# A transformer kernel: last feed-forward rounding by blocks in the bridge, mask of the first attention by key tiles, first keys by SyncE, later switch between heads

**Profile.** The page is one execution under the profiler, slowest core; times in us unless marked ns, Lnnn a source line. Parts: engine busy times, 40 slices in busy tenths (PEclk is TensorE's granted clock), DMA queues, the critical chain, the costliest instruction groups (busy, mean ns, idle before and its releaser), DMA issues. The chain is left out here.

```text
span 3109.5 us, 97407 instructions
## 1 busy us (share of the span) xinstructions
PE 2680.8 (86%) x39178; PEld 1504.6 (48%) x39178; DVE 2207.0 (71%) x4429; ACT 1925.6 (62%) x3633; POOL 237.1 (8%) x499
## 2 busy tenths in 40 slices
PE   6699999968999999849177999998589999998395
PEld 3367777642444444334053566665224444443384
DVE  3778888648999999254945899982589999992213
ACT  5266666652788887734742677775527878887112
POOL 2000000021000000000001100000220000000202
PEclk9699999996999999969687999999769999999598
DMA  3462222122121111100003322220221211110243
GB/s 112 98 191 61 77 64 65 63 89 47 39 52 43 39 39 44 50 1 0 0 26 87 103 64 64 64 54 1 79 73 43 53 39 39 39 48 2 86 141 125
DMA packets 120695, 186.56 MB, mean 60 GB/s; under 512 B 32469, under 2 KB 89846, under 8 KB 120330
## 3 DMA queue, kind: packets, MB, share of 16 engines
q1 hardware_dynamic: 113226, 158.83, 18.7%
q10 hardware_dynamic: 5568, 18.02, 2.0%
q0 software_dynamic: 1536, 4.20, 0.4%
HBM read 147.90 MB, written 32.24 MB: 58 GB/s over the span
## 5 line engine op out<-in xcount | busy, mean ns | idle before, releaser
L877 ACT ACTIVATE x0a_probs<-x0a_scores 128x512 f32<-128x512 f32 (+1 forms) x832 | 438.6, 599 | 153.0 <-PE x0a_scores L750 150.1
L877 ACT ACTIVATE x1a_probs<-x1a_scores 128x512 f32<-128x512 f32 (+1 forms) x832 | 438.5, 599 | 152.9 <-PE x1a_scores L750 149.9
L930 DVE TENSOR_REDUCE x0a_max_part<-x0a_ring 128x1 f32<-128x512 f32 x768 | 481.8, 684 | 41.3 <-PE x0a_ring L734 24.4
L930 DVE TENSOR_REDUCE x1a_max_part<-x1a_ring 128x1 f32<-128x512 f32 x768 | 481.6, 684 | 41.5 <-PE x1a_ring L734 24.7
L877 ACT ACTIVATE c_mask<-a0a_scores 128x512 f32<-128x512 f32 (+3 forms) x640 | 322.3, 535 | 190.7 <-PE a0a_scores L758 129.1
L877 ACT ACTIVATE a1a_probs<-a1a_scores 128x512 f32<-128x512 f32 (+3 forms) x640 | 311.4, 535 | 131.7 <-PE a1a_scores L763 77.9
L734 PE MATMUL x1a_ring<-x1a_k_max,x1a_q_max 97*32 97x512 bf16 (+1 forms) x4096 | 343.5, 350 | 29.9 <-DMA x1a_k_max<-x_key_row 29.3
L734 PE MATMUL x0a_ring<-x0a_k_max,x0a_q_max 96*32 96x512 bf16 (+1 forms) x4096 | 343.3, 351 | 19.4 <-DMA x0a_k_max<-kx_parts 18.9
L750 PE MATMUL a0a_scores<-a0a_q_exp,a0a_k_exp 99*32 99x512 bf16 (+3 forms) x2560 | 352.3, 351 | 5.9 <-DMA a0a_q_exp<-a0a_max_row 4.6
L734 PE MATMUL a0a_ring<-a0a_k_max,a0a_q_max 96*32 96x512 bf16 (+3 forms) x2560 | 321.1, 370 | 19.4 <-DMA a0a_band_m<-band_lines 16.1
L750 PE MATMUL x1a_scores<-x1a_q_exp,x1a_k_exp 100*32 100x512 bf16 (+1 forms) x3264 | 322.7, 382 | 9.2 <-DMA x1a_q_exp<-x1a_max_row 4.7
(11 more groups left out here) (360 smaller groups left out, 4052.4 us busy)
## 6 DMA issues: line engine op xcount, KB each, us to landing
e1x_w<-in_L_ffn_W_dram SPq DMA_DIRECT2D x16, 1024.0 KB, 8.2
c_mask<-in_mask_1x1xSxS_ff_dram ACTq DMA_DIRECT2D x4, 3202.0 KB, 22.5
q_parts<-a_parts SPq DMA_DIRECT2D x48, 128.0 KB, 1.8
k_parts<-a_parts SPq DMA_DIRECT2D x48, 128.0 KB, 1.8
a0a_q_max<-q_parts SPq DMA_DIRECT2D x16, 192.0 KB, 3.1
a0a_q_max<-q_parts SPq DMA_DIRECT2D x48, 64.0 KB, 2.9
a0a_q_exp<-q_parts SPq DMA_DIRECT2D x16, 192.0 KB
a0a_q_exp<-q_parts SPq DMA_DIRECT2D x48, 64.0 KB
```

What stands on the lines that cost most here:

```text
L877: act.activation(probs[(b * NG + g) % 2][kt - kts[0]][0:rows, lo:hi], scores[score_bank(n, b)][0:rows, lo - base:hi - base], ACT.Exp).then ...
L930: dve.tensor_reduce(max_part[:, at, c:c + 1], bank[:, 0:w], op=ALU.max, axis=AX.X).then_inc(emptied, 1)
```

**Old kernel.**

| | before |
|---|---|
| time, median of 3 | 3118.04 us (3115.76 to 3118.65) |
| profiled execution, its time | 3111.27 us |
| profiled execution, its span | 3109.5 us |
| TensorE busy | 2680.8 us, 86% |
| VectorE busy | 2207.0 us, 71% |
| ScalarE busy | 1925.6 us, 62% |
| mean granted TensorE clock | 0.911 of full speed |

**Task.**

```python
def act_qdq(x):
    qmax = 2.0 ** (ACT_BITS - 1) - 1.0
    scale = jnp.maximum(jnp.max(jnp.abs(x)) / qmax, 1e-12)
    return jnp.clip(jnp.round(x / scale), -qmax - 1.0, qmax) * scale
...
x = act_qdq(x)
up = act_qdq(x @ lpbq_dequant(w_up).T)
gate = act_qdq(x @ lpbq_dequant(w_gate).T)
sig = fixed_qdq_u16(jax.nn.sigmoid(gate))
gate = act_qdq(gate * sig)
o = act_qdq(gate * up)                      # the last rounding
return o @ lpbq_dequant(w_down).T
...
x = _layernorm(x + _L0_attn_ref(...), axis=-1)    # causal, with relative bias
x = _layernorm(x + _L0_xattn_ref(...), axis=-1)   # dense mask 2048 x 1601
x = _layernorm(x + _L0_ffn_ref(...), axis=-1)
x = _layernorm(x + _L1_attn_ref(...), axis=-1)    # causal
x = _layernorm(x + _L1_xattn_ref(...), axis=-1)
x = _layernorm(x + _L1_ffn_ref(...), axis=-1)     # routed experts
```

**Modification.** Four things. The last rounding of the feed-forward part leaves its stage; the bridge behind it gets the scale cells and rounds `hidden` by blocks of 512 tokens, three blocks ahead of the first product's close and the fourth behind it, and TensorE waits for each block. `SWITCH` of the causal attentions goes from key tile 4 to key tile 6, and with it the tile behind which the maxima are turned from 6 to 8; `split` goes from 23 to 16 of 40 units. The mask of the first attention comes in 12 transfers of one tile, one behind each of heads 1 to 12, from a ScalarE program written out for all heads instead of looped. The keys of head 0 are issued by SyncE behind its queries, in all four attentions, instead of by ScalarE beside them.

```diff
@@ def bridge
+        if rounding is not None:
+            order = [("round", 0), ("round", 1), ("round", 2), ("close", 0), ("round", 3)] + order[1:]
...
+                    if rounding is not None:
+                        pe.wait_ge(rounded, g + 1)
                     for pair in range(TB // 2 if KF else 0):
...
+                def raise_(g):
+                    tokens = hidden[:, :, g * BANK:(g + 1) * BANK]
+                    act.activation(tokens, tokens, ACT.Identity, bias=rounding[2], scale=rounding[0]).then_inc(raised, 1)
...
+                def lower(g):
+                    tokens = hidden[:, :, g * BANK:(g + 1) * BANK]
+                    dve.wait_ge(raised, g + 1)
+                    dve.tensor_scalar(tokens, tokens, MAGIC, rounding[1], ALU.subtract, ALU.mult).then_inc(rounded, 1)
@@ def attention
-    SWITCH = 4 if causal else 8
+    SWITCH = 6 if causal else 8
     TURN = SWITCH + 2
...
                     side(sp, q_exp[b], q_dram, (0, 1, 0), head_in[b], h)
-                    if known(h) > 0:
-                        side(sp, k_exp[b], k_dram, (1, 2, 2), head_in[b], h)
+                    side(sp, k_exp[b], k_dram, (1, 2, 2), head_in[b], h)
...
                     side(sp, q_max[b], q_dram, (0, 1, 0), max_in[b], h)
-                    if known(h) > 0:
-                        side(sp, k_max[b], k_dram, (1, 2, 2), max_in[b], h)
+                    side(sp, k_max[b], k_dram, (1, 2, 2), max_in[b], h)
...
-                def body_and_loads(act, h, pair, b):
-                    body(act, h, pair, b)
-                    if known(h, b) == 1:
-                        for to, what, sem in beside:
-                            act.dma_start(to, what).then_inc(sem, 16)
-
-                side(act, k_max[0], k_dram, (1, 2, 2), max_in[0], 0)
-                side(act, k_exp[0], k_dram, (1, 2, 2), head_in[0], 0)
-                per_head(body_and_loads)(act)
+                if beside:
+                    for h in range(H):
+                        body(act, h, h // 2, h % 2)
+                        for to, what, sem in beside[h - 1:h] if h >= 1 else ():
+                            act.dma_start(to, what).then_inc(sem, 16)
+                else:
+                    per_head(body)(act)
@@ def quantised_ffn
-                act.wait_ge(cells, 3 * (O + 1))
-                for f in range(F0T):
-                    add_magic(O, f, gate[:, f, :], gate[:, f, :])
...
                 scales(O, F0T)
-                for f in range(F0T):
-                    take_magic(O, f, gate[:, f, :])
@@ the calls
-                          beside=[(mask_sb[:, 4 * n:4 * n + 4, :], mask_rows[:, 4 * n:4 * n + 4, :], mask_in[n])
-                                  for n in range(3)], group=1,
+                          beside=[(mask_sb[:, t, :], mask_rows[:, t, :], mask_in[t // 4]) for t in range(12)],
...
-                   ready=[(a1_in, 16 * len(a1_loads))])
+                   ready=[(a1_in, 16 * len(a1_loads))],
+                   rounding=(q_inv[:, 4:5], q_scale[:, 4:5], magic_cell[:, 0:1]))
```

More of the change, by code:

```diff
@@ L83, in bridge @@
            affine=None, jobs=(), v_job=None, scan=None, looks=(), flag=None, arrive=None, ready=(), free_ready=(),
-           quarter=None, aside=None, early=(), beside=(), ring=4, eps=LN_EPS):
+           quarter=None, aside=None, early=(), beside=(), ring=4, eps=LN_EPS, rounding=None):
     NB = T // BANK
@@ L193, in bridge @@
         stored = [m.sem(f"stored{b}") for b in range(R)]
+        raised, rounded = m.sem("raised"), m.sem("rounded")
         scanned, own_in, spread, flagged = (m.sem(n) for n in ("scanned", "own_in", "spread", "flagged"))
@@ L332, in _ @@
                 for kind, n in order:
+                    if kind == "round":
+                        raise_(n)
                     if kind == "close" and o_tok is not None:
@@ L396, in _ @@
                 for kind, n in order:
-                    if kind == "close":
+                    if kind == "round":
+                        lower(n)
+                    elif kind == "close":
                         close(n)
@@ L1347, in _, with quantised_ffn @@
                                    ACT.Copy).then_inc(kept, 1)
-def quantised_ffn(nc, tag, x_tok, x_fm, wg, wu, gate, magic_cell):
+def quantised_ffn(nc, tag, x_tok, x_fm, wg, wu, gate, scale, inv, magic_cell):
     X, G, U, HID, O = range(5)
@@ L1364, in quantised_ffn @@
         wide = m.sb("wide", [P, 5])
-        scale = m.sb("scale", [P, 5])
-        inv = m.sb("inv", [P, 5])
         ps = [m.ps(f"ps{b}", [P, BANK]) for b in range(4)]
@@ L2042, in decoder @@
                           band_rows=band_rows_of, ident_bf=eye_bf,
-                          scan=([(mask_of(t), mask_in[t // 4], 16) for t in range(12)], largest),
+                          scan=([(mask_of(t), mask_in[t // 4], 64) for t in range(12)], largest),
                           early=x0_loads + [(x0bo[:, :], row_everywhere(a["L0_xattn_bo"]), bo_in)],
-                          beside=[(mask_sb[:, 4 * n:4 * n + 4, :], mask_rows[:, 4 * n:4 * n + 4, :], mask_in[n])
-                                  for n in range(3)], group=1,
+                          beside=[(mask_sb[:, t, :], mask_rows[:, t, :], mask_in[t // 4]) for t in range(12)],
                           lent=[[mask_sb[:, 12 + 2 * b:14 + 2 * b, :].rearrange("p t n -> p (t n)")[:, 0:T]]
@@ L2071, in decoder @@
             gate = m.sb("gate", [P, F0T, T])
+            q_scale, q_inv = m.sb("q_scale", [P, 5]), m.sb("q_inv", [P, 5])
             w = [m.sb(f"w{n}", [P, FT, D]) for n in range(3)]
@@ L2096, in decoder @@
                     dequantise(nc, "f0d", [(raw[0], wg, F0, D), (raw[1], wu, F0, D), (raw[2], wd, D, F0)], eye)
-                quantised_ffn(nc, "f0q", x_tok, fm_spare, wg, wu, gate, magic_cell)
+                quantised_ffn(nc, "f0q", x_tok, fm_spare, wg, wu, gate, q_scale, q_inv, magic_cell)
             bridge(nc, "a1", x_tok, eye, fm_spare, hidden=gate, w=wd,
```

**Outcome.** Run time went down by 0.81%.

The changed kernel takes 3092.45 us (median of 4, 3089.54 to 3092.76) against 3116.9 us before: ratio 0.9919, 95% interval 0.9902 to 0.9936, or about 25 us less (20 to 31). The forecast was 3101 us, 17 less: the right direction, the size too small by nearly a third, the measured time at the very lower edge of the stated range of 3092 to 3111.

The account below looks back on a forecast made before the run. TensorE was taken to set the pace or wait at all four places. Rounding minus 7.8, mask minus 7, switch minus 4.6 and keys plus 2 sum to minus 17.4 us: predicted 3101 us, range 3092 to 3111.

Parts of the forecast that it names:

- the term for the keys: Start of four attentions: four SyncE issues at some 0.45 us delay each by 1.8 us, less competes; plus 2 us in all.
- Rounding by blocks: Bridge behind the feed-forward part: first product needs one 512-token block, waiting 5.8 us instead of 13.7; minus 7.8 us.
- Mask: First attention: 9.6 MB burst costs TensorE 162 matmuls, 7.2 us; one 0.8 MB tile per head should starve nothing; minus 7.
- Switch: Both causal attentions: seven prologue units move to the steady part, 0.18 us each instead of 0.51; minus 2.3 us twice, 4.6.

**Why the prediction had the direction and undershot the size.**

The measured gain of about 25 us has no single source. By the stages of the traces it is: 6 us from the mask, 5 from the rounding, 3 from the later switch, 6 from the keys of the first head, 20 in all. For the remaining 5 the traces offer the clock: the kernel before typically takes some 6 us more than the execution whose trace was read, and a second trace shows that time lost in its bridges. That the changed kernel is spared it isn't shown. The step that failed is the term for the keys: the forecast priced the four issues that now stand in front of each attention's start, wrote that less would compete with them, and gave that no number. Plus 2 us was forecast, minus 6 measured, a miss of 8, as large as the undershoot. The other three terms, 19 us in the forecast, brought 14 to 15. That the total missed by no more than it did is in part luck, since this shortfall and the unexplained rest cancel.

- **Keys on SyncE behind the queries.** The forecast took the price of the issues, four at 0.45 us in front of every start, and put plus 2. The issues cost just that: in the second causal attention the keys go out 1.9 us behind the queries. But before, with ScalarE issuing the keys on a second queue while SyncE issued the queries, the 64 KB transfers of head 0 took 5.0 us (queries) and 5.6 us (keys) to land there, and the DMA engines moved 180 GB/s at a share of 1.05; with one queue in series a transfer lands in some 3 us and the engines move 207 GB/s at a share of 0.81. Counted from the first query issue, the first maximum product came 5.8 us sooner in the four starts of the changed kernel together, and with this part alone 6.2 us sooner (3108.4 us against 3117.1). Taking only the keys that the scores need off the second queue changed the time by nothing measurable (ratio 0.9998); holding back all that the first product doesn't need brought 3.3 us in the four starts. So about half is competition by transfers that could wait, and the other half is left when the two queues bring only what is needed. Whether that half comes of two queues taking turns or of something in ScalarE's queue isn't settled; that the queries on SyncE's own queue still landed in 5.0 us instead of 2.8 speaks for the first.
- The Trainium skill, "DMA: Bandwidth & Descriptors", section "Issuing engines are not separate DMA queues", says that transfers started by different engines run on the same 16 DMA engines and interleave, so that a second issuer only saves issue time. The traces agree that they interleave (in the second causal attention of before the eight transfers for head 0 land in turn, one of SyncE's and one of ScalarE's, from 3.6 to 7.6 us behind the first issue) and go further: here the second queue lost 0.8 to 1.8 us at each start.
- **Rounding by blocks.** Forecast minus 7.8. The wait it was about, from the last scale cell to the bridge's first product, went from 13.7 to 5.25 us, minus 8.5, and the blocks' prices were right (ScalarE 8.62 us for three, VectorE 1.82 each). Not foreseen: the bridge itself grew by 3.6 us. 0.7 of it is in its first 96 products (23.78 us instead of 23.03). Most of the rest goes with the clock, which fell to 1.2 GHz behind an idle gap of 3.2 us near the bridge's end (mean of the 10 us behind it 0.70 instead of 1.00), in both kernels that have this rounding and in none of the seven traces without it. Net 5 us. Why the same gap costs the clock in one order of work and not in the other isn't shown.
- **Mask.** Forecast minus 7, from 162 matmuls missing in the 40 us of the burst. With the mask alone in 12 single tiles the first attention got shorter by 9.7 us, of them 8.6 in the two heads where the burst stood: the burst had starved TensorE as the missing matmuls said. Its longest stall there, 3.66 us, ends at a product that waits for no semaphore, and the transfers of the instruction queue, some 4 to 7 us apart elsewhere in that attention, are up to 10.7 us apart. In the full change 3.3 us came back in five of the heads during which a tile comes in; 2.3 us of TensorE's idle time there are put down to no wait but to the issue of instructions. With the mask alone there was none of it. Net 6, near the forecast.
- **Switch.** Forecast minus 4.6. The prologues (the maxima worked off ahead of the first score) shrank by 3.9 and 3.8 us, a little more than priced. A moved unit, four matmuls into one bank, was priced at 0.18 us in the steady part, 1.3 us for seven. That price was right or too high: the one head that gets the seven moved units is longer by 1.3 us in the first attention and 0.8 in the second. What the forecast had at nothing is that the switch also moves the units of all other heads to other score steps. That cost nothing to be seen in the first attention and 2.8 us in the second, 0.2 a head over thirteen heads (26.0 us instead of 25.8) with as many units in each as before; no wait names a cause. Altogether the second attention's heads took 3.1 us more than in the first trace of before (a slightly shorter first head gives some back). Net 3.2.
- **The base.** The trace that the forecast rested on is of an execution of 3111 us, in which the bridge to the first cross-attention kept 2.4 GHz up to its last products (97.4 us). A second trace of the same kernel, 3118 us, has 101.9 us there and 2.5 more in the bridge to the second cross-attention. The changed kernel, traced once, has 98.7 us in the first of them and 124.6 in the second, against 126.6 and 129.1 before. Part of the measured gain may lie there; one trace of a kernel can't show it.
- **Open.** Each part alone made the kernel faster by 8, 12, 10 and 10 us, 40 in sum, where the whole brought 25 and the stages of those four traces account for 6, 10, 3 and 5. Every single part gained 2 to 7 us beyond its own stages. The kernel before varies between 3110 and 3120 us from run to run, and between its two traces the difference is in the bridges, where the clock falls; so part of this may be which falls an execution meets, but why any of four unrelated edits should shift that isn't settled.

**What to carry to other kernels.**

A transfer that a start waits for is priced by its landing, not by its issue: where a second queue brings data at the same time, look at the time from issue to landing and at the GB/s for the DMA share, and try the needed transfers in series on one queue first. A burst that is long off the critical path can still starve the supply of instructions; count matmuls per window beside the steady pace to size it, and look whether the stalls end at instructions that wait for nothing. A parameter that moves work from one place to another may also reorder what stays; price both. A median over several transfers of one tile can mix those that a start waits for with later ones; take them apart by a narrow window. Where stages are joined by short dense products between idle gaps, take two or three traces of the base before summing terms of 2 us: two traces of this kernel differ by 7 us in two bridges alone.

**What the runs showed of the hardware.**

- At the start of the second causal attention the 16 DMA engines moved 237 to 256 GB/s for a full share with one issuing engine's queue (211 at 0.89 with the keys alone changed, 207 at 0.81 in the changed kernel) and 161 to 173 with two at once (163 at 1.01 and 180 at 1.05 in two traces of before, 126 at 0.73 with the rest held back), on the same 64 KB and 192 KB transfers from DRAM.
- While 9.6 MB came in one burst (share 1.02, 338 GB/s), TensorE issued almost a fifth fewer matmuls (741 instead of 903 in 40 us) though it needed none of the data. Transfers of the instruction queue, some 4 to 7 us apart elsewhere in that attention, were 10.7 and 8.3 us apart. In the changed kernel spaces of 9.6 and 10.0 us, each with one 0.8 MB tile on its way, were followed by stalls of 0.5 and 1.8 us.
- Whether TensorE keeps 2.4 GHz over a gap of some 3 us differs from program to program at the same place (behind a gap of 3.2 us the next 10 us ran at 1.00 in seven traces and at 0.70 in the two with the rounding in the bridge), and from run to run of one program: behind the same gap of 3.16 us the next 5 us ran at 1.00 and at 0.66 in two executions of the same kernel, whose whole bridge had a mean clock of 0.92 and 0.86.
- The Trainium skill, "TensorE: Matmul & The Clock Gate", Part 1, says that the moment at which the clock changes differs between runs of one kernel. It says so of the rise once work goes on without a break. The two traces of the kernel before agree: the clock rose 3.7 us behind the first score of the second causal attention in one and 6.4 us behind it in the other.
